# Where the weight split of w_v and the constant tables are made during the launch of an attention and gate network kernel

**Trace summary.** How to read it: one execution, slowest core, us unless ns; L and a number is a source line. 1 busy time by engine, 2 the same in 40 slices (tenths; PEclk the granted TensorE clock), 3 DMA queues, 4 the chain that set the end, 5 groups by cost and what they waited for, 6 DMA issues and landing times. The chain is left out here.

```text
span 5114.3 us, 184542 instructions
## 1 busy us (share of the span) xinstructions
PE 4966.4 (97%) x76184; PEld 4074.9 (80%) x76184; DVE 3407.3 (67%) x8316; ACT 3108.0 (61%) x8073; POOL 2889.0 (56%) x2509
## 2 busy tenths in 40 slices
PE   7999999999999999999999999999999999999998
PEld 5887888878878878787787877878888888878887
DVE  7667676666766667666676666766667676676765
ACT  4556665566655666556666566665566655666655
POOL 5546565565655656555565555655546555465654
PEclk9999999999999999999999999999999999999999
DMA  2321111121111211112111211211112112121111
GB/s 85 120 73 64 70 55 74 46 74 58 55 74 46 75 58 55 74 56 73 50 58 70 74 55 50 77 52 74 55 62 70 46 74 76 40 70 69 52 62 30
DMA packets 61263, 325.85 MB, mean 64 GB/s; under 512 B 6416, under 2 KB 23824, under 8 KB 43536
## 3 DMA queue, kind: packets, MB, share of 16 engines
q1 hardware_dynamic: 49632, 297.26, 15.4%
q0 software_dynamic: 10800, 16.78, 1.7%
HBM read 288.33 MB, written 34.08 MB: 63 GB/s over the span
## 5 line engine op out<-in xcount | busy, mean ns | idle before, releaser
L1603 POOL TENSOR_TENSOR q_lo<-q_mix,q_hi 128x512 fp32r<-128x512 f32 x512 | 661.0, 1291 | 868.5 <-ACT q_hi L1059 868.4
L1072 ACT ACTIVATE probs<-bank_S,neg_max 128x512 f32<-128x512 f32 x1024 | 699.2, 684 | 738.9 <-DVE neg_max L1333 645.3
L772 PE MATMUL bank_S<-k_hi,q_lo 128*128 128x512 f32 x2048 | 878.4, 429 | 38.9 <-POOL q_lo L1603 25.0
L1333 DVE TENSOR_REDUCE neg_max<-bank_S 128x1 f32<-128x512 f32 x1024 | 696.2, 687 | 301.4 <-PE bank_S L774 296.1
L773 PE MATMUL bank_S<-k_lo,q_hi 128*128 128x512 f32 x2048 | 805.0, 393 | 0.7 <-issue 0.7
L774 PE MATMUL bank_S<-k_hi,q_hi 128*128 128x512 f32 x2048 | 805.3, 393 | 0.0
L1598 POOL TENSOR_TENSOR q_mix<-q_rope,w_pre 128x256 f32<-128x256 f32 x1024 | 634.7, 647 | 43.8 <-POOL q_lo L1603 0.4
L789 PEld LDWEIGHTS bank_M<-mixer_n,probs 64*64 64x64 f32 x32768 | 529.8, 135 | 156.5 <-issue 138.0
L789 PE MATMUL bank_M<-mixer_n,probs 64*64 64x64 f32 x32768 | 597.0, 221 | 8.7 <-DVE o_locT_lo L1442 3.4
L1629 POOL TENSOR_TENSOR l_probs<-l_probs,l_inv 128x1024 f32<-128x1024 f32 (+1 forms) x256 | 430.6, 1690 | 270.5 <-DVE l_inv L1436 269.6
L1614 POOL TENSOR_TENSOR inv_norms<-norms_c,minus_half 128x16 f32<-128x16 f32 x128 | 417.1, 3258 | 259.9 <-DVE norms_c L1370 258.1
(11 more groups left out here) (160 smaller groups left out, 11374.9 us busy)
## 6 DMA issues: line engine op xcount, KB each, us to landing
w_qkv_hi<-split_qkv SPq DMA_DIRECT2D x30, 1536.0 KB, 9.6
w_qkv_lo<-split_qkv SPq DMA_DIRECT2D x30, 1536.0 KB, 6.3
w_hi<-split SPq DMA_DIRECT2D x30, 1408.0 KB, 6.1
w_lo<-split SPq DMA_DIRECT2D x30, 1408.0 KB, 6.0
w_hi<-split SPq DMA_DIRECT2D x30, 768.0 KB, 5.3
w_lo<-split SPq DMA_DIRECT2D x30, 768.0 KB, 7.2
w_o_hi<-split_o SPq DMA_DIRECT2D x30, 512.0 KB, 3.7
w_o_lo<-split_o SPq DMA_DIRECT2D x30, 512.0 KB, 4.6
```

The lines of the kernel that those rows point to most:

```text
L772: mm(bank[k][:], q_lo[q], k_hi[:, s, :], start=(s == 0), stop=False)
L1072: fn(probs[:, n % PB, :], bank[k][:], ACT.Exp, bias=neg_max[:, n % 2:n % 2 + 1], accum_out=row_sum[:, n % 4:n % 4 + 1]).then_inc(emptied[k ...
L1333: v.tensor_reduce(neg_max[:, n % 2:n % 2 + 1], bank[k][:], AX.X, ALU.max, negate=True)\
L1603: g.tensor_tensor(q_lo[:, c % QB], q_mix[:], q_hi[:, c % QB].bitcast(F32), ALU.subtract)\
```

**Timings so far.**

| what | value |
|---|---|
| median of 3 runs | 5117.18 us (5115.65 to 5125.04) |
| the profiled execution's own time | 5116.08 us |
| its span | 5114.3 us |
| PE busy | 4966.4 us, 97% |
| DVE / ACT / POOL busy | 67% / 61% / 56% |
| granted clock, whole span | 0.996 |
| last of the queries' and keys' evictions (k_rope, ACT) | 23.43 to 24.12 us |
| start of the keys' rotation on DVE (L1291) | 26.78 us |
| first matmul of the scores (L772) | 36.39 us |
| first maximum of the scores (L1333) | 45.28 us |

**Computes.**

```python
xn = _layernorm(x)
# attention branch, 16 heads of 16
q, k, v = split(xn @ Wqkv.T + bqkv)
q, k = apply_rope(q), apply_rope(k)
logits = einsum('bhij,gh->bgij', einsum('bhid,bhjd->bhij', q, k) * SCALE, Wpre)
attn = einsum('bhij,gh->bgij', softmax(logits), Wpost)
s = (attn @ v) @ Wout.T + bout
# gate branch, 2 layers: local attention (8 heads of 64, window 128) and a gated MLP
for l in range(2):
    qkv = shift_token(x) @ wqkv[l]
    q, k = rotary_xpos(l2norm(q) * qs, l2norm(k) * ksc)
    x = x + local_attention(q, k, v) @ wo
    x = x + (a * gelu(g)) @ w2 + b2
out = x0 + s * silu(x)
```

**Change tried.** In the launch, ScalarE now makes w_v's high half directly behind w_qk's, instead of between the queries' and the keys' evictions. VectorE makes w_v's low half, the scaled w_pre, the mixer table and the rotary tables right behind the low half of the first x; before, the first three stood ahead of the keys' rotation and the rotary tables stood between the values' eviction and w_qkv's low half. The instructions and their number stay the same.

```diff
@@ ScalarE
             fn(w_qk_hi[:], raw_w_qk, ACT.Copy).then_inc(hi_split, 1)
+            act.wait_ge(heads_loads, HEADS_LOADED)
+            fn(w_v_hi[:], raw_w_v, ACT.Copy).then_inc(hi_split, 1)
...
             def talk_k(step):
-                if now.first:
-                    act.wait_ge(heads_loads, HEADS_LOADED)
-                    fn(w_v_hi[:], raw_w_v, ACT.Copy).then_inc(hi_split, 1)
                 for j in range(2):
@@ VectorE, x_turn
                     v.tensor_tensor(xT_lo[:, c, 1:N + 1], bank[k][:], xT_hi[:, c, 1:N + 1].bitcast(F32), ALU.subtract)\
                         .then_inc(emptied[k], 1)
-
-            def talk_k(step):
-                if now.first:
+                if now.first and not l:
                     dve.wait_ge(hi_split, 2)
                     v.tensor_tensor(w_v_lo[:], raw_w_v, w_v_hi[:].bitcast(F32), ALU.subtract).then_inc(w_v_split, 1)
                     dve.wait_ge(heads_loads, HEADS_LOADED)
                     tables_of_heads()
-
+                    dve.wait_ge(loads, LOADED)
+                    tables_of_rotary()
+
+            def talk_k(step):
                 dve.wait_ge(emptied["S1"], now.fill(step, "S1"))
@@ VectorE, talk_v
                 if now.first:
-                    dve.wait_ge(loads, LOADED)
-                    tables_of_rotary()
                     split_qkv_lo(0)
```

**Outcome.** The edit hardly moved the run time (-0.16%).

With the change the kernel takes 5107.99 us (median of 22 runs, 5103.34 to 5118.32) against 5116.19 us (22 runs, 5109.8 to 5125.04). The ratio is 0.9984, 95% interval 0.9978 to 0.9991, so 4.6 to 11.3 us less, with 8.2 us between the medians. The profiled execution took 5108.63 us, with a span of 5106.8 us.

What follows compares the result with a forecast made beforehand. TensorE was taken to bound the kernel, at 97% of the span, with launch waits cut reaching the end one for one. The terms 5 + 1 = 6 us of 5117.18 gave 5111 us, between 5106 and 5115.

Steps and rivals of the forecast that it cites:

- The step on qkv's start: Launch, TensorE's first qkv: with the rotary tables made before 22 us, it starts at about 40.4 instead of 45.4, 5 us.
- The step on the keys' rotation: Launch, VectorE: the keys' rotation gains only roughly 0.6 us, so the first scores start near 35.8 instead of 36.4.
- The term that was too small: Launch, from qkv on: TensorE stays at 2.4 GHz; lowered clock and VectorE's 2.00 us idle had cost up to 2 us.
- a limit by VectorE: Launch, after qkv's start: VectorE is nearly continuously busy, so part of the gain of up to 2 us may vanish.
- The whole time: Whole kernel: 5111 us, between 5106 and 5115, faster by 0.12%; chance of a change within 0.2% 0.86.
- The way to the other side: Launch: the 3.36 us subtraction delays GpSimd's second q_mix and q_lo, losing the gain and some 4 us more, 5121 us.

**Why the prediction was right, and where its sum was short.**

**What moved the time.** The main cause is that w_qkv's low half no longer waits on VectorE behind the rotary tables. Before, the tables (5.55 us) stood between the values and that subtraction, which ended at 45.36 us, and TensorE waited 4.65 us for it in front of its first qkv. With nothing but the rotary tables moved forward, the kernel took 5110.09 us against 5117.72 (ratio 0.9984, 0.9975 to 0.9993), and TensorE's second transpose of the gate branch came 6.67 us earlier, of 6.99 with the whole change. With w_v's split and the head tables moved alone it took 5115.21 us (0.9996, 0.9987 to 1.0005).

**The step on qkv's start.** The prediction was that the subtraction would run from about 36 to 39.5 us and that TensorE would go from the second scores into qkv at 40.4 instead of 45.4, for 5 us. It ran from 35.88 to 39.23, and qkv started at 40.75 instead of 45.62: 4.87 us. These are the 4.65 us of waiting and 0.53 us by which the scores start earlier, less 0.31 us by which the scores now take longer, as the clock rises later in them. The second scores, not the subtraction, now end last.

**The step on the keys' rotation.** The prediction was that it gains only some 0.6 us, though 4.91 us of work in front of it go, because VectorE and GpSimd take turns at SBUF work, and that the scores start at 35.8. It gained 0.53 us, and the scores started at 35.86. The rotation's first instruction did start 2.55 us earlier but lasted 3.23 us instead of 1.21. When GpSimd's multiplication of the queries by the cosine was cut to 1 of 512 columns, it took 1.23 us. Two details of the step were off. What w_v's low half had kept from GpSimd was worth 0.33 us (the cosine multiplication took 2.41 us instead of 2.74 and ended at 26.37 instead of 26.70); the other 0.20 us are the end of w_pre's scaling and the mixer table, which before came behind that multiplication. And w_pre's scaling had sat beside the cosine multiplication, not beside the one that ended at 23.87. Nor do the scores wait for the keys: the keys' low half was done at 34.64 us, before at 35.17, and GpSimd's low half of the queries at 35.75, before at 36.29, each time some 1.1 us later. It is GpSimd's chain that released the scores, and the forecast of the scores' start came out because both chains gained half a microsecond. The Trainium skill, page "SBUF — State Buffer", section "Who interferes with whom", states that a VectorE instruction with two SBUF inputs contends with a GpSimd one that reads SBUF, that the port pair they share is an exclusive lock, and that the order of issue decides who blocks. The runs here agree, down to the change of roles (in the run with the short cosine GpSimd's next subtraction, begun 0.02 us behind VectorE's instruction, lasted 2.37 us, against a median of 1.62).

**The term that was too small is the clock's.** It was priced at up to 2 us, and 1 us of it went into the sum, because VectorE would be busy without a break behind it. The traces have 2.15 us: from the start of qkv to the first transpose 10.33 us before and 8.18 after. With 20 matmuls put into the kernel before where TensorE had stood idle, that stretch took 8.17 us although qkv still started as late, so it is the clock, at 2.4 GHz instead of partly 1.2, and VectorE's evictions hid nothing. This was the part of the prediction's reasoning that failed: half of the clock's price was taken off for a limit by VectorE that did not show. The Trainium skill, page "TensorE: Matmul & The Clock Gate", section "What's actually happening", says that activity releases the throttle; the trace agrees: behind the idle 4.65 us the matmuls were 0.43 us apart, from 50.02 us on 0.23, and where the idle stretch was gone 0.23 from the start of qkv. The launch's sum is then 4.87 + 2.15 = 7.02 us instead of 6.

**The whole time.** It was predicted as 5111 us, between 5106 and 5115, and is 5107.99, 8.2 us below the median of before where 6 were forecast. The interval of the ratio, 4.6 to 11.3 us, holds both 6 and 7.02; no cause is claimed for the 1.2 us between 7.02 and 8.2. That the 7 us last is seen at GpSimd's first output DMA (444.5 us before): from the start of GpSimd's first multiplication it comes 7.2 and 9.2 us earlier in two traces of the whole change; the clock fell at about 73 us in the trace with 7.2 and not in the other, for some 1.2 of the 2 us between them.

**The way to the other side.** The prediction's strongest rival was that the 3.36 us subtraction would hold back GpSimd's second q_mix and q_lo and turn the gain into a loss. Half of it happened: the pair of q_mix took 4.38 us instead of 1.63, and q_lo ended at 42.32 us instead of 40.16. But the third scores, which read it, started at 57.44 us, so the delay was covered.

**What stays open.** Whether the clock's 2.1 us would last by themselves is not shown. With 20 matmuls put into the idle stretch of the kernel before, 0.3 and 1.6 us of them were left some 20 us later in two traces, and the kernel was slower as a whole (1.0011, 1.0002 to 1.0020), with 33.0 us of TensorE waits that the profile ascribes to nothing, against 25.0 (19.6 to 28.3 in all traces without the added matmuls). That kernel has instructions that the change hasn't, and its loss may be theirs alone.

**What to carry to other kernels.**

Where one engine makes constants in a launch, sort them not by size but by who waits: moving only the 5.55 us of tables in front of the one operand that TensorE lacked let it start 4.61 us earlier and gave another 2.09 by the clock, while moving 4.91 us in front of another operand gave 0.52, as GpSimd's multiplication stood in the way then anyway and TensorE waited for GpSimd's result. Long times of small VectorE instructions (here 2.38 us for 16 columns, 0.17 without a neighbour) can be a sign of a GpSimd instruction beside them, and a stretch where GpSimd is idle is where such work belongs. Price an idle stretch of TensorE with what the lowered clock costs behind it.

**What the runs showed of the hardware that was not expected.**

Work put into an idle stretch of TensorE was not free: 20 matmuls where it had waited 4.65 us made the kernel 6 us slower, although all they delayed at the spot was the start of qkv, by 0.2 to 0.5 us. What differs in the profile is the sum of TensorE's waits of the kind "issue" (time in which it waited for nothing that the profile shows), 33.0 and 33.5 us against 25.0; that these are the loss was not tested. Single ones are long, 3.65 us at 4868 us there, and 3.27 us at 4855 us in the kernel with the whole change, where the longest before is 1.5 us. They also go along with the difference between two executions of the whole change: 24.5 us of them in a span of 5106.8, 28.3 us in one of 5111.5.

The same short wait is followed by a fall of the clock in one execution and not in another. At the second transpose of the gate branch TensorE waited 2.06 to 2.09 us in all eight traces; it ran at half clock from 58.3 us in one of the two with the 20 added matmuls, and from 59.5 us in the one with w_v and the head tables moved alone. In the other six it stayed at 2.4 GHz there.
